# Gathering rows for a capacity-limited mixture of experts: buffers for all eight experts, gathers further ahead, output products in parts of 2 and 3 tiles

**Trace summary.** How to read it: one execution, slowest core, us unless ns; L and a number is a source line. 1 busy time by engine, 2 the same in 40 slices (tenths; PEclk the granted TensorE clock), 3 DMA queues, 4 the chain that set the end, 5 groups by cost and what they waited for, 6 DMA issues and landing times. The chain is left out here.

```text
span 3025.9 us, 50008 instructions
## 1 busy us (share of the span) xinstructions
PE 2770.4 (92%) x17716; PEld 1938.1 (64%) x17716; DVE 2107.9 (70%) x4508; ACT 1731.9 (57%) x3340; POOL 1752.1 (58%) x1540
## 2 busy tenths in 40 slices
PE   7999999999999999989994787999999999999376
PEld 6995565656656565648883674666666666665276
DVE  5667777777777777666776435877877778777632
ACT  5665777776776767676772343544544545445142
POOL 0004989898898989891110573555555555555067
PEclk9999999999999999989996798999999999999588
DMA  3015444444544545420002331000000000000033
GB/s 101 1 58 129 119 117 117 115 114 109 130 106 113 123 106 131 105 71 5 23 15 67 72 60 33 2 5 5 9 5 6 5 9 5 5 6 9 28 84 50
DMA packets 146695, 179.65 MB, mean 59 GB/s; under 512 B 31571, under 2 KB 76176, under 8 KB 145936
## 3 DMA queue, kind: packets, MB, share of 16 engines
q1 hardware_dynamic: 132368, 165.72, 21.7%
q0 software_dynamic: 14080, 10.73, 2.7%
HBM read 56.51 MB, written 17.72 MB: 25 GB/s over the span
## 5 line engine op out<-in xcount | busy, mean ns | idle before, releaser
L1982 POOL TENSOR_TENSOR arena<-arena 128x512 f32<-128x512 f32 x1152 | 1447.0, 1284 | 565.7 <-ACT arena L1325 450.8
L1605 DVE TENSOR_REDUCE top<-psum 128x1 f32<-128x512 f32 x1536 | 974.6, 677 | 196.0 <-PE psum L917 123.6
L1325 ACT ACTIVATE arena<-psum 128x512 f32<-128x512 f32 x1536 | 840.8, 600 | 240.7 <-PE psum L917 141.3
L909 PE MATMUL psum<-stack 96*128 96x512 f32 (+1 forms) x2048 | 627.5, 426 | 16.5 <-ACT arena L1325 9.3
L960 PE MATMUL psum<-arena,values 128*32 128x512 f32 (+1 forms) x3072 | 477.6, 597 | 3.4 <-ACT arena L1325 3.4
L909 PEld LDWEIGHTS psum<-stack 96*128 96x128 f32 (+1 forms) x2048 | 344.0, 191 | 198.1 <-DVE top L1605 87.7
L960 PEld LDWEIGHTS psum<-arena,values 128*32 128x32 f32 (+1 forms) x3072 | 134.0, 119 | 290.0 <-issue 284.8
L917 PE MATMUL psum<-stack 64*128 64x512 f32 x2048 | 292.5, 399 | 11.8 <-DVE top L1605 5.6
L1951 POOL TENSOR_SCALAR rstd<-mv 128x4 f32<-128x4 f32 x56 | 13.0, 233 | 480.0 <-DVE mv L1466 478.1
L1636 DVE RECIPROCAL psum<-psum 128x128 f32<-128x128 f32 x256 | 228.5, 934 | 25.3 <-PE psum L999 25.3
L917 PEld LDWEIGHTS psum<-stack 64*128 64x128 f32 x2048 | 200.4, 184 | 59.0 <-issue 26.0
(11 more groups left out here) (189 smaller groups left out, 3895.3 us busy)
## 6 DMA issues: line engine op xcount, KB each, us to landing
stack<-halves SPq DMA_DIRECT2D x768, 128.0 KB, 2.3
qk_ring<-qk_split SPq DMA_DIRECT2D x64, 256.0 KB, 2.9
v_ring<-v_split SPq DMA_DIRECT2D x32, 256.0 KB, 3.0
tokens<-xn SPq DMA_DIRECT2D x16, 256.0 KB, 2.4
arena<-in_wg SPq DMA_DIRECT2D x16, 256.0 KB
arena<-in_wu SPq DMA_DIRECT2D x16, 256.0 KB
arena<-in_wd SPq DMA_DIRECT2D x16, 256.0 KB
wqkv<-in_w_qkv SPq DMA_DIRECT2D x2, 1536.0 KB, 9.5
```

The source lines that it names most:

```text
L909: return T_.matmul(bk, st[0:k, side, h, cols], st[0:k, 1 - side, h, :], start=True, stop=True)
L1325: S_.activation(prob[l][tile % N_PROB[l]][:, h, :], psum[:, bank[key], :], ACT.Exp, scale=scale).then_inc(released[bank[key]], 1)
L1605: give(V_.reduce_max(top[i][:, column:column + 1], psum[:, bank[key], :], AX.X), key)
L1982: ins = G_.tensor_tensor(to[:, h, :], old[:, h, :], prob[l][tile % N_PROB[l]][:, h, :], ALU.add)
```

**Timings so far.**

| | before |
|---|---|
| time, median of 3 runs | 3015.39 us (3015.31 to 3015.74) |
| span of the profiled execution | 3025.9 us |
| TensorE matmuls busy | 2770.4 us (92%) |
| VectorE busy | 2107.9 us (70%) |
| ScalarE busy | 1731.9 us (57%) |
| GpSimd busy | 1752.1 us (58%) |
| gathers (L2005) | 80, median 997 ns of GpSimd, issued 1677.5 to 2987.6 us |
| scatters (L2017) | 80, median 1554 ns (first stage) and 1565 ns (second) |
| first stage, start of first gather to start of last scatter | 1677.5 to 1821.6 us |
| second stage, the same | 2873.6 to 3020.1 us |

**Computes.**

```python
def _L1_ffn_ref(x, router_w, wg, wu, wd):
    E, K, CF = 8, 2, 1.25
    B, L, D = x.shape
    xf = x.reshape(-1, D)
    N = xf.shape[0]
    capacity = max(1, int(CF * N / E))
    probs = jax.nn.softmax(xf @ router_w.T, axis=-1)
    topw, topi = jax.lax.top_k(probs, K)
    topw = topw / (topw.sum(-1, keepdims=True) + 1e-06)
    ...
    keep = rank < capacity
    pos = jnp.where(keep, rank, capacity)
    disp = jnp.zeros((E, capacity + 1, D), x.dtype).at[se, pos].set(xf[st])
    disp = disp[:, :capacity]
    g = jnp.einsum('ecd,edf->ecf', disp, wg)
    u = jnp.einsum('ecd,edf->ecf', disp, wu)
    eo = jnp.einsum('ecf,efd->ecd', jax.nn.silu(g) * u, wd)
    gathered = eo[se, jnp.minimum(pos, capacity - 1)]
    contrib = gathered * (sw * keep.astype(x.dtype))[:, None]
    out = jnp.zeros_like(xf).at[st].add(contrib)
    return out.reshape(B, L, D)
```

**Patch.**

`rows_in` gets a buffer and a semaphore for each of the eight experts; six of them lie over `stack[2]`, which the stage doesn't use otherwise. The gathers of the first four experts (20 tiles) are issued ahead of the first scatter, and four tiles are gathered between the scatters of one expert and the next until all 40 are. `narrow` is divided into tiles 0 and 1, and tiles 2 to 4.

```diff
--- before.py
+++ after.py
@@ -56,6 +56,8 @@
 C_WIDTH = C_EMPTY + SLOT_ROWS
 PER_ROW = P // EXPERTS
 REACHED = 4.0
+AHEAD, BETWEEN = 4, 4
+NARROW = ((0, 2), (2, SLOT_TILES))
 
 
 def constants():
@@ -485,7 +487,10 @@
         QH, QL, KH, KL = range(4)
         halves = [sb(f"halves{i}", [P, 4, SEQ], f32r) for i in range(2)]
         N_STACK = 3
-        stack = [sb(f"stack{i}", [P, 2, 4, SEQ], f32r) for i in range(N_STACK)]
+        stack, stack_at = [], []
+        for i in range(N_STACK):
+            stack_at.append(next_byte())
+            stack.append(sb(f"stack{i}", [P, 2, 4, SEQ], f32r))
 
         split = (halves, halves + [stack[i][:, 1, :, :] for i in range(2)])
         top_rows = [stack[i][:, 0, 0, :] for i in range(N_STACK)]
@@ -589,7 +594,11 @@
         carve = Carve(here)
         hid1 = [carve(HID1 // P, CAP) for _ in range(2)]
         token_of, empty = carve(SLOT_ROWS), carve(SLOT_ROWS)
-        rows_in = [carve(SLOT_TILES, DIM + EXPERTS) for _ in range(2)]
+        row_bytes = 4 * SLOT_TILES * (DIM + EXPERTS)
+        rows_in = [nc.alloc_sbuf_tensor_at(f"rows_in{i}", [P, SLOT_TILES, DIM + EXPERTS], fp32,
+                                           offset=stack_at[2] + row_bytes * i) for i in range(EXPERTS - 2)]
+        assert len(rows_in) * row_bytes <= 4 * 8 * SEQ
+        rows_in += [carve(SLOT_TILES, DIM + EXPERTS) for _ in range(2)]
         slot_weight = carve(EXPERTS, SLOT_TILES)
         gated = [carve(HALF_CAP) for _ in range(3)]
         rows_out = [carve(SLOT_TILES, DIM) for _ in range(2)]
@@ -659,7 +668,7 @@
         max_rows = sems("max_rows", N_STACK)
         tokens_stored = sems("tokens_stored", 2)
         gate_up_in, down_in = sems("gate_up_in", 2), sems("down_in", 2)
-        rows_ready = sems("rows_ready", 2)
+        rows_ready = sems("rows_ready", EXPERTS)
         no_token, weights_stored, sums_stored = sem("no_token"), sem("weights_stored"), sem("sums_stored")
         scattered = sem("scattered")
 
@@ -723,6 +732,9 @@
 
         def experts_in(sems_, s, e, each):
             return sems_[e % 2], each * (s * EXPERTS // 2 + e // 2 + 1)
+
+        def rows_gathered(s, e):
+            return rows_ready[e], 16 * SLOT_TILES * (s + 1)
 
         def eps_of(key):
             return OUT_EPS if key[0] == "y" else LN_EPS
@@ -1096,11 +1108,10 @@
                         ins.then_inc(hot_used, 1)
 
             def turn_gathered(s, e):
-                i = e % 2
-                pe.wait_ge(*experts_in(rows_ready, s, e, 16 * SLOT_TILES))
+                pe.wait_ge(*rows_gathered(s, e))
                 for part, (lo, hi) in enumerate(((0, 4), (4, SLOT_TILES))):
                     bk, done = place(("rows", s, e, part))
-                    turn(bk, [rows_in[i][:, t, 0:DIM] for t in range(lo, hi)]).then_inc(done, 1)
+                    turn(bk, [rows_in[e][:, t, 0:DIM] for t in range(lo, hi)]).then_inc(done, 1)
 
             def experts1(s):
                 search(s)
@@ -1125,7 +1136,7 @@
                         turn_gathered(s, e + 1)
                     pe.wait_ge(*read(("wide", s, e, HID1 // P - 1, 1)))
                     pe.wait_ge(*experts_in(down_in, s, e, 16))
-                    for part, (lo, hi) in enumerate(((0, 4), (4, SLOT_TILES))):
+                    for part, (lo, hi) in enumerate(NARROW):
                         bk, done = place(("narrow", s, e, part))
                         for t in range(lo, hi):
                             for f in range(HID1 // P):
@@ -1894,8 +1905,8 @@
                 def turn_gathered(e):
                     i = e % 2
                     flat = halves[i].rearrange("p a b -> p (a b)")
-                    dve.wait_ge(*experts_in(rows_ready, s, e, 16 * SLOT_TILES))
-                    tick(V_.tensor_scalar(slot_weight[:, e, :], rows_in[i][:, :, DIM + e], 0.5, None, ALU.mult),
+                    dve.wait_ge(*rows_gathered(s, e))
+                    tick(V_.tensor_scalar(slot_weight[:, e, :], rows_in[e][:, :, DIM + e], 0.5, None, ALU.mult),
                          slot_weights)
                     for part, (lo, hi) in enumerate(((0, 4), (4, SLOT_TILES))):
                         key = ("rows", s, e, part)
@@ -1990,22 +2001,20 @@
                 yield
 
             def experts1(s):
-                def gather_rows(e):
-                    i = e % 2
+                def gather_rows(numbers):
                     pool.wait_ge(*read(("tokens", s)))
                     for event in all_tokens_sent(s):
                         pool.wait_ge(*event)
                     pool.wait_ge(no_token, 48 * SLOT_TILES)
                     pool.wait_ge(weights_stored, 16 * BATCHES * (s + 1))
-                    if e >= 2:
-                        pool.wait_ge(*written(("rows", s, e - 2, 1)))
-                        pool.wait_ge(slot_weights, s * EXPERTS + e - 1)
-                    for t in range(SLOT_TILES):
-                        r = e * SLOT_TILES + t
+                    if s:
+                        pool.wait_ge(slot_weights, EXPERTS)
+                    for r in numbers:
+                        e, t = divmod(r, SLOT_TILES)
                         G_.indirect_dma_start(
-                            rows_in[i][:, t, :], None, tokens,
+                            rows_in[e][:, t, :], None, tokens,
                             bass.IndirectOffsetOnAxis(ap=token_of[:, r:r + 1].bitcast(u32), axis=0),
-                            bounds_check=(SLOT_TILES + TILES) * P - 1, oob_is_err=False).then_inc(rows_ready[i], 16)
+                            bounds_check=(SLOT_TILES + TILES) * P - 1, oob_is_err=False).then_inc(rows_ready[e], 16)
 
                 def scatter_rows(e):
                     pool.wait_ge(sums_stored, 16 * BATCHES * (s + 1))
@@ -2013,17 +2022,19 @@
                         pool.wait_ge(*(all_scattered(s, e - 1) if e else all_scattered(0, EXPERTS - 1)))
                     for t in range(SLOT_TILES):
                         r = e * SLOT_TILES + t
-                        pool.wait_ge(*read(("narrow", s, e, t // 4)))
+                        pool.wait_ge(*read(("narrow", s, e, int(t >= NARROW[0][1]))))
                         G_.indirect_dma_start(
                             (sums, out_rows)[s], bass.IndirectOffsetOnAxis(ap=token_of[:, r:r + 1].bitcast(u32), axis=0),
                             rows_out[e % 2][:, t, :], None, bounds_check=(TILES if s else SLOT_TILES + TILES) * P - 1,
                             oob_is_err=s == 0, compute_op=ALU.add).then_inc(scattered, 16)
 
-                gather_rows(0)
-                gather_rows(1)
+                gathered = AHEAD * SLOT_TILES
+                gather_rows(range(gathered))
                 for e in range(EXPERTS):
-                    if e + 2 < EXPERTS:
-                        gather_rows(e + 2)
+                    if e:
+                        more = min(gathered + BETWEEN, SLOT_ROWS)
+                        gather_rows(range(gathered, more))
+                        gathered = more
                     scatter_rows(e)
                 yield
 
@@ -2142,8 +2153,8 @@
                 yield
                 sp.wait_ge(normed, plan.xn.number[key] + 1)
                 if s:
-                    for j in range(2):
-                        sp.wait_ge(*experts_in(rows_ready, 0, EXPERTS - 2 + j, 16 * SLOT_TILES))
+                    for e in range(EXPERTS):
+                        sp.wait_ge(*rows_gathered(0, e))
                 here = slice(b * TILES_B, (b + 1) * TILES_B)
                 Y_.dma_start(tokens_v[:, here, 0:DIM], xn[i][:, :, :]).then_inc(tokens_stored[i], 16)
                 yield
```

**After the run.** New time over old: 0.9971, so close to no change.

| | before | after |
|---|---|---|
| time, median of 6 runs each | 3015.6 us (3015.31 to 3019.55) | 3008.14 us (3004.98 to 3012.95) |
| ratio, 95% interval | | 0.9971 (0.996 to 0.9982) |
| span of the profiled execution | 3025.9 us | 3004.7 us (its own time 3007.05 us) |
| GpSimd busy | 1752.1 us | 1751.8 us |
| TensorE matmuls busy | 2770.4 us | 2766.3 us |

The kernel became faster by 7.5 us, 0.25% by the medians, where 18 us had been forecast. The two spans differ by 21.2 us, nearly three times as much: one of the two profiles doesn't show what the timed executions do.

The account below looks back on a forecast made before the run. GpSimd's queue of indirect DMAs was taken to bound the expert stages; 6.6 and 2.4 us made 9.0 us per stage, 18.0 us in all: 3015.4 - 18.0 = 2997.4 us. Predicted 2997.5 us, range 2992 to 3004.

Parts of the forecast that it names:

- five gathers fewer behind the first scatter: GpSimd's queue, each expert stage: 20 gathers in place of 25 after the first scatter, 5 x 1.33 = 6.6 us less.
- an earlier first scatter: Start of each expert stage's scatters: the first waits for two tiles of matmuls and copies, not four, 2.4 us less.
- the thin place: TensorE, expert stages: 13.0 us an expert against rounds of 14.7 us; at 14 us, some 2 us per stage come back.
- way to a slower kernel: Expert stages: four gathers leave scatter landings uncovered, five more rounds per stage pay 2.55 us, 25.5 us, giving 3023 us; slower 0.02.

**Why the forecast of 18 us was two and a half times too large.**

The changed kernel took 3008.14 us against 3015.6 us, 7.5 us less, and 3004.39 us against 3016.52 us, 12.1 us less, when both kernels were timed again. The forecast was 9.0 us for each of the two expert stages: 6.6 us for five gathers fewer behind the first scatter, and 2.4 us for an earlier first scatter.

**The main cause of the gain is as forecast.** In an expert stage GpSimd issues indirect DMAs back to back from the first scatter on, and five gathers of 1.3 us each were taken from behind the first scatter and put ahead of it, where GpSimd had been idle. From the first to the last scatter the changed kernel takes 105.1 us (mean of four stages in two profiles), and kernels with the old order of gathers and the old parts take 112.0 us (mean of six stages in three profiles, the first profile of before left out): 6.9 us a stage, where 6.6 had been forecast. With eight buffers and semaphores but the old order of gathers the stages stayed at 139.2 and 138.6 us and the kernel took 3022.18 us against 3018.39 us. With the new order as the only difference from that kernel they are 132.9 and 132.1 us, so it is the order and not the buffers. Behind the first scatter the 25 gathers of the old order take 34.4 us from start to start and the 20 of the new one 26.9 us, while the 40 scatters take nearly the same, 77.6 and 78.2 us (means of the same six and four stages).

**The step that failed: the start of the first scatter, 2.4 us a stage.** The forecast read from one profile that GpSimd was idle for 12.89 us before the first scatter; five gathers, 6.6 us, fit there with room to spare, and output products in parts of 2 and 3 tiles were to bring the scatter 2.4 us forward on top. A second profile of the same kernel shows 7.65 us of idle time. The 20 gathers and the gaps between them take 26.5 us, and with the old parts the copies of the first four tiles were ready after 26.6 to 27.3 us in any case. So the two parts of the change compete for the same gap. The gathers took nearly all of it, and the first scatter moved by 0.4 us on the mean, in place of 2.4, which is 4.0 us less than forecast in the two stages. With the finer parts alone it moved by 2.4 and 2.2 us, to 24.9 and 24.5 us after the first gather, and the kernel gained 0.14% (ratio 0.9986, 0.9977 to 0.9996). With the gathers ahead and the old parts the ratio was 0.9967, beside 0.9962 with both.

**What had gone unseen in the profile.** The profile that the forecast was read from held 17.7 us of waits of VectorE and 15.7 us of ScalarE that it could put down to nothing on the core, all in the expert stages. The first expert's products were late by some 5 and 7 us in it; in the first stage TensorE's 48 matmuls ahead of the output product had gaps of 3.25 us in all and took 11.70 us of busy time in place of 9.68, which is the whole delay of 5.2 us. None of the seven later profiles, one of them of the same kernel, has such a row, or puts the first scatter later than 27.4 us. Its span of 3025.9 us was 10.5 us above the timed 3015.39, while in every later profile the span was 1.8 to 2.5 us below the time of its own execution. That was there to be seen, and it suggests that about 12 us in the rows were not in the time (10.5 and 1.8 us, an estimate). What the engines waited for in that execution stays open.

**A cost that the forecast put at nothing.** Each expert got its own semaphore for its gathered rows. The end of the program, from the start of the last scatter, takes 8.0 us with eight and 5.8 us with two. Adding the six semaphores to the kernel before, and nothing else, gave 7.96 us. That is 2.2 us back. Another 0.6 us lies outside the span: the timed executions of the kernels with two row buffers are 1.8 to 1.9 us longer than their spans, and those with eight 2.3 to 2.5 us, in all but two of 27. The kernel with eight semaphores and two buffers has 1.84 us in its one execution, so it is not the semaphores by this; what it is stays open.

**The sum.** Two stages at 6.9 + 0.4 us, less 2.2 us, are 12.4 us, 0.9959 of the time; with the 0.6 us outside the span, 11.8 us and 0.9961. The second comparison gave 12.1 us by its medians and a ratio of 0.9962 (0.9948 to 0.9976), which agrees. The first gave 7.5 us and 0.9971, with an interval (0.996 to 0.9982) at whose lower edge this sum lies; by the medians some 4 us of the first comparison are left over. The profile taken with it lost time outside the expert stages: 1055.79 us between the stages, where the other seven profiles have 1052.0 to 1053.3. The end of the attention layer accounts for about 3 us of that: four matmuls and the 64 of the output projection took 1.98 and 9.45 us, the 64 in a window with a mean granted clock of 0.77 (between the levels of 1.2 and 2.4 GHz), in place of 1.08 and 7.36 us in the second profile of the changed kernel. That is one execution; what the others of the first comparison lost is not shown. The start of the first stage, too, which the change doesn't touch, lay anywhere from 1674.1 to 1682.2 us in eight profiles. Whether the changed kernel loses the projection's clock more often than the one before is not settled by these runs: of the eight profiles six have 7.4 us for the 64 matmuls, one of the changed kernel 9.5 and one of the kernel before 8.0 us.

**What was right to discount.** The forecast named TensorE as the thin place, with 13.0 us an expert against GpSimd's rounds of 14.7 us (five scatters and four gathers). It held: between the first scatter and the last no indirect DMA waited for TensorE's products for longer than the ordinary 0.3 us between issues. The forecast's way to a slower kernel, in which four gathers no longer cover the landing of the scatters, didn't come about: only experts 6 and 7, with no gathers ahead of them, wait 2.45 to 2.97 us. The chain of waits of the changed kernel shows how long a landing takes (start, us, what):

```profile
1797.89 3.25 DMA sums<-arena
```

The last scatter of an expert starts at 1797.89 and lands 3.25 us later, although its record on GpSimd is 1.55 us long. The Trainium skill, page "Perfetto Trace Analysis", section "DMA Instruction — SWDGE (GPSIMD)", says that the profiled end of such an instruction is the point at which its descriptors are written and not the end of the data's movement; by that, the trace agrees, with 1.55 us for the one and 3.25 us for the other. The next expert's first scatter starts 4.0 us after this one's last, and 4 us is what the forecast counted. Four gathers, 5.35 us, begin 0.3 us behind the record of 1.55 us and cover the rest.

**What to carry to other kernels.**

A sum built on idle time needs the idle time of a typical execution: hold the span of the profile against the timed runs first, and where it is longer by as much as the gain that is looked for, or an engine waits for something without a name in the stage at hand, take the size of the gap from a bound (here, when the products could have been ready) and not from the row. Two edits that use the same gap need not add: work moved into a gap and an event brought forward out of it share its length. Here they claimed 6.6 and 2.4 us of a gap that was 7.0 to 7.7 us long in the ordinary executions of the old order and parts, and were paid 7.3 us together. Count also what each added object costs at the end of the program.

**What the runs showed of the hardware.**

Six semaphores more on GpSimd's indirect DMAs lengthened the end of the program by 2.2 us, about 0.36 us each by an estimate (2.2 / 6), in every profile (7.96 to 8.03 us in five with eight, 5.76 to 5.83 us in three with two). An indirect DMA of 128 rows keeps GpSimd busy for 1.0 us when it gathers and 1.55 us when it adds into device memory, each with 0.3 us behind it, with two buffers and semaphores or eight. One execution of the eight profiled kept VectorE and ScalarE waiting for up to 5.1 us at a time without a releaser on the core.
